# An RWKV-6 layer with a Hadamard FFN: the software pipeline is skewed by half a turn

**Profile.** The page is one execution under the profiler, slowest core; times in us unless marked ns, Lnnn a source line. Parts: engine busy times, 40 slices in busy tenths (PEclk is TensorE's granted clock), DMA queues, the critical chain, the costliest instruction groups (busy, mean ns, idle before and its releaser), DMA issues.

```text
span 240.0 us, 3984 instructions
## 1 busy us (share of the span) xinstructions
PE 219.9 (92%) x1440; PEld 186.6 (78%) x1440; DVE 154.5 (64%) x344; ACT 92.3 (38%) x197; POOL 104.5 (44%) x106
## 2 busy tenths in 40 slices
PE   6997997896986999999999999999999799999992
PEld 4666764684865998987779999877789799868991
DVE  2299669946164799356956993569749944346333
ACT  2137533351442623411576335024772353112520
POOL 3072135777174377325613575057125645012441
PEclk9999799999999999999999999999999999999999
DMA  6904900000002000000030000000200000000101
GB/s 170 374 1 116 377 13 1 0 3 0 1 1 90 0 0 3 0 0 4 0 131 0 3 0 3 1 3 1 76 12 3 0 0 3 0 1 3 44 0 44
DMA packets 4931, 8.89 MB, mean 37 GB/s; under 512 B 593, under 2 KB 3249, under 8 KB 4529
## 3 DMA queue, kind: packets, MB, share of 16 engines
q1 hardware_dynamic: 4496, 8.39, 10.0%
q10 hardware_dynamic: 416, 0.25, 0.4%
HBM read 7.60 MB, written 1.05 MB: 36 GB/s over the span
## 4 chain that ended last, share of the span: by engine, by line
PE 38%; DVE 21%; issue 20%; POOL 12%; ACT 6%; DMA 2%; POOLq 0%; DVEq 0%; ACTq 0%
PE bank L1230 8%; DVE A L746 6%; PE bank L1078 5%; DVE wdec L738 5%; PE bank L1241 4%; ACT A L531 3%; PE bank L1122 3%; DVE h L883 2%; PE bank L1197 2%; POOL wg_lo L403 2%; DVE rq L733 2%; DVE mixed L706 2%; PE bank L1216 2%; DMA xT<-xT_dram 2%; PE bank L1151 1%
## 5 line engine op out<-in xcount | busy, mean ns | idle before, releaser
L383 POOL TENSOR_TENSOR kq<-kq,wdec 128x256 f32<-128x256 f32 x28 | 23.2, 828 | 51.5 <-PE bank L1122 51.5
L1122 PE MATMUL bank<-rq,kq 128*128 128x128 f32 x224 | 32.2, 287 | 4.1 <-DVE rq L733 3.4
L410 POOL TENSOR_TENSOR h_lo<-h,h_hi 128x256 fp32r<-128x256 f32 x32 | 28.7, 899 | 14.5 <-ACT h_hi L597 14.5
L1122 PEld LDWEIGHTS bank<-rq,kq 128*128 128x128 f32 x224 | 28.3, 195 | 8.5 <-DVE rq L733 6.1
L733 DVE TENSOR_TENSOR rq<-rq,wdec 128x512 f32<-128x512 f32 x28 | 24.0, 859 | 7.0 <-PE bank L1122 5.3
L582 ACT ACTIVATE sg<-bank,wsu 128x256 f32<-128x256 f32 x32 | 15.1, 471 | 31.4 <-PE bank L1230 31.4
L883 DVE SCALAR_TENSOR_TENSOR h<-bank,wsu,sg 128x256 f32<-128x256 f32 x32 | 15.3, 478 | 12.9 <-ACT sg L582 12.9
L706 DVE SCALAR_TENSOR_TENSOR mixed<-bank,vec,xx 128x256 f32<-128x256 f32 x40 | 17.1, 472 | 8.7 <-PE bank L1048 8.2
L1230 PE MATMUL bank<-xh_hi,wu_lo 128*128 128x256 f32 x64 | 20.4, 319 | 1.0 <-DVE h L883 0.8
L738 DVE TENSOR_TENSOR wdec<-wdec 128x256 f32<-128x256 f32 (+6 forms) x28 | 17.6, 628 | 3.1 <-ACT A L531 3.1
L1241 PE MATMUL bank<-wd_hi,h_lo 128*128 128x256 f32 x64 | 19.3, 301 | 0.0
(11 more groups left out here) (137 smaller groups left out, 513.7 us busy)
## 6 DMA issues: line engine op xcount, KB each, us to landing
wdownT<-wdown_dram SPq DMA_DIRECT2D x1, 1024.0 KB, 7.2
wup<-wup_dram SPq DMA_DIRECT2D x1, 1024.0 KB, 6.4
wgate<-wgate_dram SPq DMA_DIRECT2D x1, 1024.0 KB, 9.7
xtok<-xtok_dram SPq DMA_DIRECT2D x4, 256.0 KB, 3.3
xT<-xT_dram SPq DMA_DIRECT2D x3, 257.0 KB, 3.6
out_dram<-outs SPq DMA_DIRECT2D x3, 256.0 KB, 2.2
const<-const_dram SPq DMA_DIRECT2D x1, 417.0 KB, 7.8
xT<-xT_dram SPq DMA_DIRECT2D x1, 256.0 KB, 3.9
```

Of the source, the lines that this page charges most:

```text
L383: nc.gpsimd.tensor_tensor(kk, kk, ww, ALU.mult).then_inc(k_scaled, 1)
L410: nc.gpsimd.tensor_tensor(hs[1][:, it], h[:, it % HB], hs[0][:, it].bitcast(F32), ALU.subtract).then_inc(hl_ready, 1)
L1122: last = nc.tensor.matmul(bank[LEVEL_BANK[n % 2]][:, a * Q:(a + 1) * Q].rearrange("p (e b l) -> p e b l", e=2, l=Ln), kq[:, c, j * Q:(j + ...
```

**Starting point.**

- median of two runs: 243.15 us (240.86, 245.44)
- profiled execution: 242.04 us, span 240.0 us
- TensorE (PE) busy: 219.9 us, 92%
- VectorE (DVE) busy: 154.5 us, 64%
- ScalarE (ACT) busy: 92.3 us, 38%
- GpSimd (POOL) busy: 104.5 us, 44%
- mean granted TensorE clock: 0.992

**Task.**

```python
xx = shifted - hidden
z = tanh((hidden + xx * maa_x) @ w1).reshape(T, 5, 32)
mw, mk, mv, mr, mg = einsum('tfd,fdc->ftc', z, w2)
xw, xk, xv, xr, xg = (hidden + xx * (maa_n + mn) for n in "wkvrg")
r, k, v, g = xr @ W_r.T, xk @ W_k.T, xv @ W_v.T, silu(xg @ W_g.T)
w = exp(-exp(tanh(xw @ dw1) @ dw2 + decay))
def step(S, inputs):                       # per head, 1024 tokens in order
    kv = k_t[:, None] * v_t[None, :]
    out_t = r_t @ (u[:, None] * kv + S)
    return kv + w_t[:, None] * S, out_t
att = (groupnorm(out) * gamma + beta) * g @ W_o.T
y = layernorm(x + att)
h = fwht(y * SU_ug) / 64                   # Walsh-Hadamard transform
h = silu(h @ W_gate.T * ws_gate) * (h @ W_up.T * ws_up)
h = fwht(h * SU_dp) / 64
out = layernorm(y + h @ W_down.T * ws_dp)
```

**Change tried.** The order of every engine's program is dealt out anew. In turn g, the projections of group g+1 now run beside the levels of group g (as they did in turn 0 alone), and behind the levels come the chunks, the r and gate projections of group g+1 (the last gate projection waits for the last turn), the up, gate and down matmuls of the FFN of group g-1 and the head norm and W_o of group g. Group 0's norm transpose, W_o and first layer norm go from the end of turn 0 into the levels of turn 1. The rotation of y goes into the levels. The FFN starts one half turn later. The gate tile gT gets two buffers, banks and waits change, the split of the FFN weights into low parts is cut into quarters on GpSimd, and the warming matmuls at the end of turn 0 go. Cut to its core, with the new orders of GpSimd, ScalarE, VectorE and TensorE in this order, and then the removed end of turn 0 on TensorE:

```diff
-MIX_BANK = {"w": 6, "k": 1, "r": 0, "v": 7, "g": 5}
+MIX_BANK = {"w": 6, "k": 1, "r": 0, "v": 5, "g": 0}
-DEC2_BANK = 0
+DEC2_BANK = 6
-KT_BANK = 1
-KT_BANK_0 = 6
+KT_BANK = 6
-NT_BANK = 3
-UG_BANK = [5, 6]
-V_MIX_BANK = 4
-def mix_bank(g, n):
-    return V_MIX_BANK if n == "v" and g > 1 else MIX_BANK[n]
-def kT_bank(g):
-    return KT_BANK if g else KT_BANK_0
+def ug_bank(r, it):
+    return ((3, 1) if r < G - 1 else (5, 1))[it % 2]
+def nT_bank(g):
+    return 7 if g < G - 1 else 3
...
+            def turn(g):
+                adds = {2: (0,), 3: (1, 2), 4: (3,), 5: (4,)}
                 for n in range(7):
                     scale_k(g, n)
+                    for i in adds.get(n, ()):
+                        mix_add(g + 1, i)
+                    if g == 1 and n == 1:
+                        split_low(wg, wgate, whi_ready, 2, wg_lo_ready, 3)
+                    if g == 1 and n == 3:
+                        rsqrt1(0)
+                if g == 1:
+                    for q in range(4):
+                        split_low(wd, wdown, wd_hi_ready, 1 + q // 2, wd_lo_ready, q)
+                h_low(g, 0)
                 group_rsqrt(g)
+                for it in range(1, 4):
+                    h_low(g, it)
+                if g > 1:
+                    rsqrt2(g - 1)
+                for it in range(4, 7):
+                    h_low(g, it)
                 rsqrt1(g)
+                h_low(g, 7)
...
+            def turn(g):
+                bonus_out(g)
+                diagonal(g)
+                z(g + 1)
+                if g == 1:
                     affine(0)
+                    decay_tanh(2)
                     y_signed(1)
+                    rectangles(1, 5)
+                    x_rotated(1)
+                else:
+                    y_signed(g)
                     x_rotated(g)
+                    decay_tanh(g + 1)
                     rectangles(g, 5)
+                decay_exp(g + 1)
+                rectangles(g, 6)
+                kT_out(g)
+                k_out(g + 1)
+                decay(g + 1)
+                silu(g, 0)
+                square(g)
+                v_out(g + 1)
+                h_high(g, 0)
+                r_out(g + 1)
+                silu(g, 1)
+                h_high(g, 1)
+                if g + 1 < G - 1:
                     g_out(g + 1)
+                silu(g, 2)
+                h_high(g, 2)
+                silu(g, 3)
+                h_high(g, 3)
+                affine(g)
+                for it in range(4, IT):
+                    silu(g, it)
+                    h_high(g, it)
...
+            def levels_turn_1():
+                level(1, 0)
+                level(1, 1)
+                gate(0)
+                level(1, 2)
+                mix(2, 0)
+                level(1, 3)
+                moments1(0, halves(WO_BANK))
+                mix(2, 1)
+                mix(2, 2)
+                level(1, 4)
+                norm1(0, halves(WO_BANK))
+                mix(2, 3)
+                level(1, 5)
+                y_butterfly(1)
+                mix(2, 4)
+                level(1, 6)
+                x_low(1)
+            def levels_turn_2():
+                level(2, 0)
+                level(2, 1)
+                y_butterfly(2)
+                level(2, 2)
+                x_low(2)
+                mix(3, 0)
+                level(2, 3)
+                mix(3, 1)
+                mix(3, 2)
+                level(2, 4)
+                mix(3, 3)
+                level(2, 5)
+                mix(3, 4)
+                level(2, 6)
+            def behind_levels(g):
                 state(g, 0)
+                swiglu(g, 0)
+                if g > 1:
+                    moments2(g - 1, res2, res2_ready)
                 group_norm(g)
+                state(g, 1)
+                r_u_k(g + 1)
+                swiglu(g, 1)
                 group_norm_apply(g)
+                swiglu(g, 2)
+                swiglu(g, 3)
+                gate(g)
+                swiglu(g, 4)
+                if g > 1:
+                    norm2(g - 1, res2)
+                swiglu(g, 5)
+                if g + 2 < G:
+                    token_mix(g + 2)
+                residual1(g)
+                swiglu(g, 6)
+                swiglu(g, 7)
+                residual2(g)
+                norm1(g, res[:])
...
+            def first_turn():
+                diagonal(0)
+                level(0, 0)
+                loaded("W_g")
+                channels(0, "g", g_psum)
+                level(0, 1)
+                z(1)
+                level(0, 2)
+                mix_tiled(1)
+                rotate_down(0)
+                level(0, 3)
+                rotate_down(1)
+                level(0, 4)
+                dec1(1)
+                mix_gate(1)
+                level(0, 5)
+                channels(1, "k", k_psum)
+                level(0, 6)
+                dec2(1)
+                k_transpose(0)
+                chunk(0, 0)
+                rotate_down(2)
+                chunk(0, 1)
+                channels(1, "r", r_psum)
+                v(1)
+                channels(1, "g", g_psum)
+                rotate_down(3)
+            def levels_turn_1():
+                diagonal(1)
+                level(1, 0)
+                z(2)
+                level(1, 1)
+                norm_transpose(0)
+                mix_tiled(2)
+                level(1, 2)
+                loaded("W_o")
+                w_o(0, add_x=True)
+                level(1, 3)
+                dec1(2)
+                level(1, 4)
+                y_transpose(1)
+                channels(2, "k", k_psum)
+                level(1, 5)
+                mix_gate(2)
+                rotate_x(1)
+                dec2(2)
+                level(1, 6)
+                v(2)
+            def levels_turn_2():
+                diagonal(2)
+                level(2, 0)
+                z(3)
+                level(2, 1)
+                y_transpose(2)
+                mix_tiled(3)
+                level(2, 2)
+                rotate_x(2)
+                level(2, 3)
+                dec1(3)
+                level(2, 4)
+                channels(3, "k", k_psum)
+                mix_gate(3)
+                level(2, 5)
+                dec2(3)
+                level(2, 6)
+                v(3)
+            def behind_levels(g):
+                k_transpose(g)
+                chunk(g, 0)
+                up_gate(g, 0)
+                chunk(g, 1)
+                channels(g + 1, "r", r_psum)
+                up_gate(g, 1)
+                if g + 1 < G - 1:
+                    channels(g + 1, "g", g_psum)
+                up_gate(g, 2)
+                norm_transpose(g)
+                up_gate(g, 3)
+                up_gate(g, 4)
+                up_gate(g, 5)
+                w_o(g)
+                up_gate(g, 6)
+                up_gate(g, 7)
+                down(g, 0)
+                down(g, 1)
+            def last_turn():
+                g = G - 1
                 diagonal(g)
+                level(g, 0)
+                channels(g, "g", g_psum)
+                level(g, 1)
+                y_transpose(g)
+                level(g, 2)
+                rotate_x(g)
+                level(g, 3)
+                up_gate(g, 0)
+                level(g, 4)
+                up_gate(g, 1)
+                level(g, 5)
+                up_gate(g, 2)
+                level(g, 6)
+                up_gate(g, 3)
+                k_transpose(g)
+                chunk(g, 0)
+                up_gate(g, 4)
+                chunk(g, 1)
+                up_gate(g, 5)
+                up_gate(g, 6)
+                up_gate(g, 7)
+                norm_transpose(g)
+                down(g, 0)
+                w_o(g, add_x=True)
+                down(g, 1)
+                keep_warm(3)
+                y_transpose(G)
+                keep_warm(3)
...
-                    keep_warm(1, b=STATE_BANK[0])
-                    norm_transpose(0)
-                    loaded("W_o")
-                    keep_warm(3, b=STATE_BANK[0])
-                    w_o(0, add_x=True)
-                    keep_warm(6, b=STATE_BANK[0])
-                    y_transpose(1, first=True)
-                    keep_warm(3)
...
-            mix_gate(0)
+            mix_gate(0)
-            loaded("W_g")
-            channels(0, "g", g_psum)
-            turn(0, first=True)
-            pe.wait_ge(wu_lo_ready, 1)
-            pe.wait_ge(wg_lo_ready, 1)
-            pe.wait_ge(wd_lo_ready, 2)
-            for g in range(1, G - 1):
-                turn(g)
-            turn(G - 1, last=True)
+            first_turn()
+            levels_turn_1()
+            pe.wait_ge(wu_lo_ready, 4)
+            pe.wait_ge(wg_lo_ready, 4)
+            pe.wait_ge(wd_lo_ready, 4)
+            behind_levels(1)
+            levels_turn_2()
+            behind_levels(2)
+            last_turn()
```

(203 more changed lines are left out.)

201 lines of the change are left out of this document (49 added, 152 removed).

**Forecast.** VectorE and TensorE were both taken as full in the middle turns, VectorE ending last in turn 1's levels. Terms -13 + 11 + 2 + 4 - 1 = +3 us on 242 gave 245 us, range 235 to 254.

**Effect.** The kernel now needs 13.9% more time.

The changed kernel took 277.71 us (median of 11 executions, 275.24 to 285.57) against 245.32 us of the kernel before on the same chip (median of 10): a ratio of 1.1395, 95% interval 1.1316 to 1.1474, slower. Executions of one kernel differ with the TensorE clock that they were granted (here a mean of 0.950 in the fastest, 0.907 in the slowest), so times are compared as ratios of the faster executions to those of the kernel before, run beside them, and stages with their clock beside them.

The account below looks back on a forecast made before the run.

Parts of the forecast that it names:

- 5 to 6 us of VectorE's work: Turn 1's levels: gate, moments, norm and the rotation's VectorE part come back there, adding an estimated 5 to 6 us.
- VectorE is what ends last: Turn 1's levels: VectorE's work sets the stage, put at 28 us; TensorE has only about 23 us there.
- The tail of turn 0: End of turn 0: norm, gate, W_o, first layer norm and rotation, mostly waits and warming matmuls, go: about -13 us.
- the start: Start of the kernel: loses about 1 us, entered as -1 in the sum.
- The split of wdown: Turn 1, behind the last K scaling: GpSimd splits all of wdown, 2 x 2.35 us; TensorE waits about 3 us more.
- The steady cost of the new order: Turn 2 about 23 + 28 = 51 us, +2; last turn +4; up/gate matmuls follow the levels instead of filling them.
- The last turn: Takes over a gate projection, transpose and rotation, with two more up/gate tiles behind its levels: +4 us.
- Turn 2's levels: Levels of turn 2, without the head of group 0: about 23 us of the turn's 51.

Follow-up runs that it names:

- two other runs: Changed kernel with the second state update ahead of the group norm alone (276.0 us); changed kernel with all three reorderings plus warming matmuls (257.8 us).

**Why the prediction was wrong.**

**The main cause.** The forecast was 3 us more; the profiled spans differ by 36.9 us. Of the 33.9 us between, 18.4 lie in turn 1 (put at 60 us, measured 78.4), 9.2 ahead of it (14 us less were forecast, 4.8 came), 5.0 in turn 2 and 1.3 in turn 3. The largest piece is the levels of turn 1, which went from 20.7 to 42.4 us, 21.7 of the 36.9: the order in which each engine does its work held them up, behind the head of group 0 and the split of wdown. Moving work within the new order alone (the rotation of y behind the last level, the split of wdown among the levels, the second state update ahead of the group norm) took the kernel from 277.7 to 261.75 us, some 14 us by the ratios, with no instruction added or removed.

The 21.7 us add up from three parts. 13.6 us went when the head of group 0 (norm transpose, gate, W_o, first layer norm, rotation) was put back to the end of turn 0: the stage then took 28.9 us. Some 2.9 of these are a wait of VectorE for the diagonal at the start of the stage, 4.0 us against 1.1, because ScalarE first did a late part of the split of wdown and the gate of group 1, and did both earlier in that run. 4.6 us are the split of wdown, which GpSimd does behind the last level while TensorE waits. The rest, 3.5 to 3.7 us, is what the levels of turn 2 show too (24.4 against 20.7 us). The place of the head is not by itself what made the kernel slower: with it put back, the end of turn 0 grew by 10.7 us and the kernel took 280.9 us. What it costs in turn 1 is about what it saves in turn 0; the forecast had set 5 to 6 us of VectorE's work against 13 us saved.

TensorE's lower clock is a second cost, not apart from these: warming matmuls in the waits alone brought the kernel from 277.7 to 267.7 us, but left the stage at 38.9 us at the full clock.

**The step that failed: "VectorE is what ends last".** The prediction took VectorE's work for what sets turn 1's levels and put them at 28 us, and 3 more for wdown. The work was sized well: 16.7 us of VectorE before, 0.9 more for the mixes and 5 to 6 for the head and rotation make about 23, and VectorE was busy 23.0 us. But the stage took 42.4. What ended last was a chain across four engines, each in its fixed order. W_o stood ahead of level 3, the moments of its result behind that level, the reciprocal root behind two mixes on GpSimd, y behind mixes and level 4 on VectorE, the transpose of y ahead of level 5: TensorE stood 6.2 us with level 5 behind it in its order. VectorE was full around this wait (7.8 of the 8 us from 90 to 98), much of it with work that y did not need, but it stood idle for 4.0 us at the start of the stage and for 4.2 us right behind the wait. With the rotation of y and the split of wdown only moved in the order, the stage took 34.7 us at the same clock (0.85 against 0.84); with VectorE's second state update moved ahead of the group norm too, it took 33.2 us. The busy time of an engine is only a lower bound for such a stage: it took 1.8 times VectorE's and 1.6 times TensorE's (27.0 us).

The Trainium skill, page "TensorE: Matmul & The Clock Gate", section "Architectural detail: the array is 16× 32×32, not 1× 128×128", says that ScalarE and VectorE work off their queues strictly first in, first out, and GpSimd so in each of its cores. This case's trace agrees for GpSimd: the moments were done at 92.7 us, and the reciprocal root, an operation of 0.7 us, started at 96.2, after the two mixes ahead of it, though GpSimd stood idle until 93.6.

**The clock was left out.** The prediction said nothing of it, and the mean granted clock fell from 0.992 to 0.936. Of some 34 us, warming matmuls alone brought back about 9; once the waits had been shortened by order, they brought about 4 (261.75 to 257.8 us), hardly more than the noise. The change also dropped the 13 warming matmuls from the end of turn 0, which the prediction counted only as time saved.

**The tail of turn 0: right direction, half the size.** Taking the head off the end of turn 0 was to bring 13 us. The next diagonal came at 72.1 instead of 76.9 us, so 4.8 us, of which 1.7 came from the start (1 was forecast). The stage behind turn 0's levels went from 25.7 to 19.6 us at a clock of 0.83, and the levels of turn 0 grew by 2.9. In two other runs, where it ran at the full clock, the stage behind them took 15.3 us.

**The split of wdown: right in kind.** TensorE was to wait about 3 us for it; it waited 4.6.

**The steady cost of the new order: right mechanism, too small.** Up and gate matmuls no longer fill the levels; they follow them. Turn 2 was put at 51 us against 49 and took 56.0 (24.4 + 31.6), 54.6 with warming matmuls. The last turn was put at 4 us more and took 5.3 more (44.63 against 39.35 us). Turn 2's levels alone came out close to what was forecast from VectorE's work: 24.4 us for 23, VectorE busy 20.4 of them. There the same way of counting nearly held; group 0's head does not run through these levels.

**What stays open.** The best order tried, with warming, took 257.8 us, about 16 us over the kernel before by the ratio. Its levels of turn 1 still take 33.0 us; with the head put back the stage, less its wait for wdown, took 24.3 us, as turn 2's levels do, so the head and what ScalarE does late are its excess; but which of the steps (W_o ahead of level 3, moments ahead of the mixes, ScalarE's late split and gate ahead of the diagonal) costs what was not taken apart. The new PSUM banks and the waits that come with them were not tried by themselves either.

**What to carry to other kernels.**

When two dependent chains are laid beside each other on engines that work in fixed order, follow each chain's links through all engines and ask at each link what stands in front of it; the busy time of the fullest engine only bounds the stage from below. Independent work that fills waits (the up and gate matmuls of the kernel before) was worth more here beside a chain of dependent steps than a second such chain (a turn of 49 us before, of 54.6 to 56 us after). A reordering that opens waits on TensorE pays for them again in matmuls at the lower clock, so the warming matmuls that it takes out may have been doing work.

**What the hardware showed that was not expected.**

Waits took the clock from TensorE, and it came back late. Windows of 2 us of the kernel after, columns as above:

```profile
90.00:92.00 2.00, 1.49 (x10) 0.97 (x8) 1.97 (x6) 0.38 (x1) 0.58 (x1) 1.00 0.00 0
92.00:94.00 2.00, 0.00 (x0) 0.00 (x0) 1.93 (x11) 0.00 (x0) 0.36 (x1) 1.00 0.00 0
94.00:96.00 2.00, 0.00 (x0) 0.00 (x0) 2.00 (x3) 0.00 (x0) 2.00 (x2) 0.63 0.00 0
96.00:98.00 2.00, 0.01 (x1) 0.01 (x1) 1.92 (x5) 0.00 (x0) 1.51 (x3) 0.50 0.00 0
98.00:100.00 2.00, 2.00 (x7) 1.82 (x8) 0.72 (x2) 0.47 (x1) 1.09 (x1) 0.50 0.24 82
100.00:102.00 2.00, 2.00 (x8) 1.64 (x8) 0.00 (x0) 0.00 (x0) 0.00 (x0) 0.67 0.14 49
102.00:104.00 2.00, 1.94 (x12) 1.36 (x11) 1.07 (x2) 0.73 (x2) 1.03 (x1) 1.00 0.00 0
```

TensorE stood idle from about 92 to 98 us; the granted clock fell from 1.00 to 0.50 (2.4 to 1.2 GHz) inside the wait and stayed there for the first matmuls after it. So the projection of k, right behind the longest wait and right ahead of level 5, took 3.10 us; eight matmuls of that shape take 1.89 us at the full clock. The Trainium skill, page "TensorE: Matmul & The Clock Gate", section "HAM oscillation — how this bites in real kernels", tells of a kernel whose every burst of matmuls behind a wait starts at the lower clock. This case's trace agrees for its long waits, with a wait on engines where that page has one on a DMA. Not every wait did it: the levels of turn 2, whose longest is 2.97 us, ran at 1.00 throughout in this execution.
